# Two-layer graph attention: comparing and masking VectorE's tiles in one operation

### What is the reference?

```python
# layer 1 (one head):  x = layernorm(x + elu(softmax(where(adj, leaky(s1+s2), -9e15)) @ (x @ W)))
# layer 2:
x_proj = einsum('bnd,hdf->bhnf', x, W)                       # 8 heads, 16 features each
e = leaky_relu(e_src[..., :, None] + e_dst[..., None, :], 0.2)
e = e + (softplus(beta_tilde) * log(adj + 1e-6))[:, None]
e = where(adj > 0, e, neg_inf)
h = einsum('bhij,bhjf->bhif', softmax(e, -1), x_proj)
x = layernorm(x + concat_heads(h) @ W_out.T)
```

### What does the change do?

VectorE's tiles no longer go through `C`. One `scalar_tensor_tensor` per tile compares the row of scores with the tile's bounds (0 or 1) and multiplies by the mask byte, and writes the byte into `Hm`. It waits for the same buffer as the mask did. The int32 mask then covers only tiles 0 to c0 - 1, those of ScalarE. The separate VectorE compare, which ran one head ahead, is gone, and with it the two that ran inside layer 1's last step.

```diff
@@ step of layer 1, last batch
                     table_max(b - 2)
-                    compare(0, 0)
                     tables(b - 2)
-                    compare(0, 1)
                     proj(b - 1, True)
                     table_max(b - 1)
-                    dve.wait_ge(out_ps, BS)
                     mask(0, 0)
@@
-            def compare(b, h):
+            def mask(b, h):
                 n = b * H + h
+                c0 = scalar_chunks(b, h)
                 dve.wait_ge(srow_ld[h % 4], (b * 2 + h // 4 + 1) * 16)
                 if h % 4 == 0:
                     dve.wait_ge(cmpq_ld[h // 4], (b + 1) * 16)
-                if not (isinstance(b, int) and n < NC):
-                    dve.wait_ge(hm_ok, n - NC + 1)
-                for c in range(scalar_chunks(b, h), NT):
-                    last = v.tensor_scalar(C[h % NC][:, c, :], srow[h % 4][:], cmpq[h // 4][:, h % 4, 1, c:c + 1], None,
-                                           ALU.is_gt)
-                last.then_inc(ccmp_v, 1)
-
-            def mask(b, h):
-                n = b * H + h
-                dve.wait_ge(ccmp_a, n + 1)
-                dve.wait_ge(ccmp_v, n + 1)
                 if not (isinstance(b, int) and n < 2):
                     dve.wait_ge(hd_ps, n - 1)
-                v.scalar_tensor_tensor(Hm[h % 2][:].rearrange("p t n -> p (t n)").bitcast(I32),
-                                       C[h % NC][:].rearrange("p t n -> p (t n)").bitcast(I32), EDGE_SHIFT,
-                                       Gt[:].rearrange("p t n -> p (t n)").bitcast(I32),
+                else:
+                    dve.wait_ge(out_ps, BS)
+                for c in range(c0, NT):
+                    last = v.scalar_tensor_tensor(Hm[h % 2][:, c, :].bitcast(U8), srow[h % 4][:],
+                                                  cmpq[h // 4][:, h % 4, 1, c:c + 1], Gt[:, c, :].bitcast(U8),
+                                                  ALU.is_gt, ALU.mult)
+                last.then_inc(ccmp_v, 1)
+                dve.wait_ge(ccmp_a, n + 1)
+                v.scalar_tensor_tensor(Hm[h % 2][:, 0:c0, :].rearrange("p t n -> p (t n)").bitcast(I32),
+                                       C[h % NC][:, 0:c0, :].rearrange("p t n -> p (t n)").bitcast(I32), EDGE_SHIFT,
+                                       Gt[:, 0:c0, :].rearrange("p t n -> p (t n)").bitcast(I32),
                                        ALU.logical_shift_left, ALU.bitwise_and).then_inc(hm_ok, 1)
@@ step of layer 2
-                    if not (is_last(b) and h == H - 1):
-                        compare(*((bb, hh + 1) if hh + 1 < H else (b + 1, 0)))
                     mask(bb, hh)
                     if h >= 2:
                         parts(b, h - 2)
```

### What does the profiler show before the change?

The page is one execution under the profiler, slowest core; times in us unless marked ns, Lnnn a source line. Parts: engine busy times, 40 slices in busy tenths (PEclk is TensorE's granted clock), DMA queues, the critical chain, the costliest instruction groups (busy, mean ns, idle before and its releaser), DMA issues.

```text
span 704.2 us, 24734 instructions
## 1 busy us (share of the span) xinstructions
PE 583.9 (83%) x10612; PEld 558.8 (79%) x10612; DVE 610.2 (87%) x1017; ACT 561.0 (80%) x648; POOL 245.2 (35%) x204
## 2 busy tenths in 40 slices
PE   3768798998898877497897987997997987997963
PEld 3468798898887777397897987997997987997962
DVE  2975788898995699869999999899999999899862
ACT  3856976697683698599999998998998997999600
POOL 5000310220222206146442671742652671655401
PEclk9889999999997999899999998998999998999996
DMA  6700023113206121323242242242252242241021
GB/s 218 219 1 1 13 78 93 47 45 91 62 2 185 33 94 48 107 96 94 92 150 71 90 143 88 85 150 69 88 155 83 76 152 93 86 132 62 3 61 30
DMA packets 57058, 61.35 MB, mean 87 GB/s; under 512 B 5760, under 2 KB 47744, under 8 KB 56960
## 3 DMA queue, kind: packets, MB, share of 16 engines
q1 hardware_dynamic: 39200, 50.90, 22.9%
q10 hardware_dynamic: 17760, 8.95, 4.7%
HBM read 50.66 MB, written 8.65 MB: 84 GB/s over the span
## 4 chain that ended last, share of the span: by engine, by line
DVE 32%; PE 12%; issue 10%; ACT 7%; DVEq 1%; POOLq 0%; ACTq 0%; POOL 0%
DVE Hm L948 11%; DVE C L938 10%; ACT C L572 7%; DVE Sb L977 6%; PE HH L1250 4%; DVE yout L1010 2%; PE HH L1252 2%; PE OUT L1250 1%; DVE Sb L988 1%; DVE Sb L989 1%; PE OUT L1252 1%; DVE stats L803 1%; PE XT L1259 1%; PE HH L1248 1%; PE HH L1269 1%
## 5 line engine op out<-in xcount | busy, mean ns | idle before, releaser
L572 ACT ACTIVATE C<-srow,cmpq 128x1024 uint8<-128x1024 f32 x363 | 378.9, 1138 | 0.7 <-ACT es_row L545 0.7
L948 DVE SCALAR_TENSOR_TENSOR Hm<-C,Gt 128x2048 int32<-128x2048 int32 x64 | 158.3, 2473 | 16.6 <-PE HH L1252 7.7
L1250 PE MATMUL HH<-V,Hm 128*128 128x102 bf16 x2048 | 146.5, 216 | 0.0
L448 POOL TENSOR_TENSOR V<-xp,BD 128x272 f32 (+1 forms) x64 | 77.2, 1227 | 193.6 <-PE HH L1252 174.7
L1250 PE MATMUL OUT<-V,Hm 128*128 128x102 bf16 x2048 | 137.6, 209 | 0.0
L1115 PE MATMUL OUT<-hA,Pt 128*128 128x129 f32 x1024 | 129.5, 283 | 6.8 <-DVE hp L822 6.8
L938 DVE TENSOR_SCALAR C<-srow,cmpq 128x1024 uint8<-128x1024 f32 x149 | 132.5, 935 | 0.1
L1115 PEld LDWEIGHTS OUT<-hA,Pt 128*128 128x128 f32 x1024 | 124.7, 198 | 8.7 <-issue 6.4
L1250 PEld LDWEIGHTS HH<-V,Hm 128*128 128x128 fp8e4 x2048 | 115.7, 100 | 0.0
L1250 PEld LDWEIGHTS OUT<-V,Hm 128*128 128x128 fp8e4 x2048 | 108.4, 97 | 0.2
L1252 PE MATMUL HH<-V,GtN 128*128 128x51 bf16 x2048 | 96.9, 188 | 0.0
(11 more groups left out here) (156 smaller groups left out, 732.1 us busy)
## 6 DMA issues: line engine op xcount, KB each, us to landing
srow<-es_scratch SPq DMA_DIRECT2D x64, 512.0 KB, 3.8
xin<-in_x_dram SPq DMA_DIRECT2D x8, 512.0 KB, 6.4
Pt<-in_adj_dram SPq DMA_DIRECT2D x8, 512.0 KB, 6.1
xres<-in_x_dram SPq DMA_DIRECT2D x8, 512.0 KB, 5.5
xres<-x_scratch ACTq DMA_DIRECT2D x8, 512.0 KB, 6.7
out_dram<-yout ACTq DMA_DIRECT2D x8, 512.0 KB, 3.6
x_scratch<-x1b SPq DMA_DIRECT2D x7, 512.0 KB, 3.8
cmpq<-cmps SPq DMA_DIRECT2D x16, 32.0 KB, 3.4
```

Source lines behind the costliest of these rows:

```text
L448: last = pool.tensor_tensor(v[:, :, e, :, 0].rearrange("p t (k f) -> p t k f", k=2), xp[:, :, bass.ds(n + e, 1), :].to_broadcast([P, NT, 2 ...
L572: last = a.activation(C[h % NC][:, c, :], srow[h % 4][:], ACT.Sigmoid, scale=STEEP, bias=cmpq[h // 4][:, h % 4, 0, c:c + 1])
L948: v.scalar_tensor_tensor(Hm[h % 2][:].rearrange("p t n -> p (t n)").bitcast(I32), C[h % NC][:].rearrange("p t n -> p (t n)").bitcast(I32), ...
L1250: mm(o, Hm[h % 2][:, c, t * P:(t + 1) * P], hi[:, c, :], start=False, stop=False)
```

### What were the times without the change?

| | before |
|---|---|
| time, median of 3 | 704.29 us |
| profiled execution: time / span | 705.98 / 704.2 us |
| TensorE (matmul) busy | 583.9 us, 83% |
| VectorE busy | 610.2 us, 87% |
| ScalarE busy | 561.0 us, 80% |
| GpSimd busy | 245.2 us, 35% |
| granted TensorE clock, mean | 0.94 |

### Did it help?

Change in run time: +7.8%.

| | before | after |
|---|---|---|
| time, median | 704.86 us (4 runs) | 759.63 us (4 runs) |
| ratio to before, 95% interval | | 1.0777 [1.0741, 1.0812] |
| span of the profiled execution | 704.2 us | 758.7 us |
| VectorE busy | 610.2 us | 655.0 us |
| VectorE not busy (span - busy) | 94.0 us | 103.7 us |

The kernel is slower by 54.8 us. Of the 54.5 us in the spans, 44.8 are VectorE's busy time and 9.7 its idle time.

What follows compares the result with a forecast made beforehand. VectorE was taken to bound layer 2. The sum was 704 + 3 (exchange) + 16 (GpSimd's stretching) + 5 (start of layer 2) + 1 (later waiting) = 729 us, lowered to 726 for less stretching of the masks; range 708 to 740.

Steps and rivals of the forecast that it cites:

- VectorE bounds layer 2, so added work goes into the end: Layer 2: VectorE works 49.5 of 50 us, ScalarE 47.2, so VectorE time added per head goes almost whole into the end.
- Price of the new operation: VectorE's 149 tiles: 1.22 us each, 181.8 us, like line 798; stretched by GpSimd to about 1.33 us, +16 us.
- The mask saves its share: The 64 masks on VectorE: dropping VectorE's 149 of 512 tiles removes 46.1 of 158.3 us.
- fall away from the masks in turn: VectorE's masks: part of GpSimd's stretching will go, so the forecast is 726 us instead of the sum of 729.
- What the compare's place is worth: Layer 2 start: head 0 +3.6 us, head 1 +1.5 us; later, waiting for the head two before, nothing to 5, taken as 1.
- The rival: New VectorE operation: byte output makes it 1.08 us beside GpSimd, 21 us back, near 698 us; faster by over 0.5% given 0.10.

### Why was the prediction wrong?

**The main cause.** The change makes the kernel slower by 54.8 us (704.86 to 759.63) for two reasons that act almost independently. The larger is VectorE's occupation: with the new operation kept one head ahead, as the old compare was, the kernel took 740.14 us, +35.3, with VectorE busy 42.0 us longer. The smaller is the place: with only the old compare moved behind the wait for the table buffer it took 726.49 us, +21.6, with VectorE's idle time 20.4 us longer and its work 2.4 us shorter. The changed kernel, which has both, lies 19.5 us above the run with the new operation one head ahead and 33.1 us above the run with the old compare moved.

**What the prediction said,** 726 us in a range of 708 to 740. It had the direction right, but +21 us where +54.8 came; the time lies outside the range.

*VectorE bounds layer 2, so added work goes into the end.* Right. VectorE was fullest before and after, and 42.0 us more work (the new operation one head ahead) cost 35.3 us. Leaving the mask operand out of the new operation, in the changed kernel's order, took 83.4 us off these operations and 61.2 us off the time, down to 698.38 us.

*Price of the new operation, 1.22 us alone and 1.33 on average.* Nearly right: 202.7 us / 149 = 1.36 us, +70.2 us over the compares where the prediction had 65 (49 + 16). Without GpSimd's preparation of the values it was 183.5 / 149 = 1.23. The layer 1 operation of the same form (78.1 / 64 = 1.22 us) was a good yardstick. The tier table of the Trainium skill, page "VectorE: DVE Perf Modes", section "The perf-mode tier table", puts float32 work on one SBUF tensor at twice the base rate and on two tensors at the base rate, and the page's errata section gives (N + 151) / 0.96 ns for a float32 addition of two tensors: worked out for 1024 elements, an estimate of 1.22 us. The runs agree for this operation too, which reads float32 and bytes and writes bytes: 1.23 us with the mask operand, and 105.6 / 149 = 0.71 us for the compare with one source, both without GpSimd's preparation of the values.

*The mask saves its share, 149 of 512 tiles, 46.1 us.* **This is the first step that failed.** It saved 27.7, which is 18.4 us less. Two things were wrong. The 158.3 us contained GpSimd's stretching: without GpSimd's preparation of the values the mask fell only from 146.4 to 106.5 us, 39.9 (the share of tiles would have been 42.6, so a little of each mask's time does not shrink with its tiles either). The other 12 us is stretching that moved. GpSimd starts when a head ends on TensorE, and that is also when VectorE may begin on the next table. In the kernel before, the compare bore most of the stretching (26.9 us of it, 132.5 - 105.6; the mask 11.9, 158.3 - 146.4); in the changed one the mask bears 24.1 us (130.6 - 106.5) and the new operation 19.2 (202.7 - 183.5). The prediction saw the stretching and charged 16 us for the new operation, and then hoped that part would "fall away from the masks in turn"; the opposite happened. The whole toll went from 38.8 to 43.3 us. With the new operation one head ahead the split was another (215.3 and 117.6 us) and the sum the same: 332.9 against 333.3 us, where the prediction's terms made 310. With the old operations the sum did depend on the place a little: 290.8 us one head ahead, 283.8 behind the wait. Undisturbed prices would have given most of the added work at once: 149 x (1.23 - 0.71) - 39.9 = +38 us, against the 42.5 measured in these two groups.

*What the compare's place is worth: 5 us at the start of layer 2 and 1 us later on.* **The second step that failed.** Moved by itself the compare cost 21.6 us. In its trace the combined heads of the first batch of layer 2 are written at 333.8 us instead of 326.0, and those of the last batch at 703.2 instead of 684.6: 7.8 us come in the first batch and 10.8 us in the seven after it, about 1.5 us each. That 7.8 lies near the 5 predicted is luck. The prediction meant heads 0 and 1, and counted 4 tiles of VectorE for head 0 where the kernel has 3; the tables of these two heads were complete only 0.9 and 0.3 us later with the old compare moved, and 2.3 and 2.6 us later in the changed kernel, and the rest of the 7.8 came with heads 2 to 7. With the old compare moved, 28.7 us of idle stood in front of the compares and 6.7 in front of the masks; in the kernel before it was 0.1 and 16.6 us. TensorE has to end the head two before. VectorE used to fill that time with the compare; the moved compare waits, and from the second batch on all eight waits of more than 1 us (15.5 us together) come right behind a head with one tile for VectorE, which leaves too little to fill it.

In numbers, from the prediction's sum of 729: the mask 18.4 us too little, the new operation 5 us too little, the compare's place some 15 us too little. With these it would have been 767, against the 759.6 measured. The remainder is about what the added work did not cost (35.3 us of time for 42.0 of work) and what the two causes have in common (56.9 against 54.8).

*The rival, a byte output that makes the operation 1.08 us even beside GpSimd,* did not occur: 1.23 us without GpSimd's preparation of the values, 1.36 with it.

**Stays open.** In the run with only the compare moved, how the 20.4 us of added idle divide is known in part: the idle in front of compares and masks grew from 16.7 to 35.4 us, and 6.7 of it is the mask waiting for the compare right in front of it, which the changed kernel does not have. So the place in the change itself may be worth less than 21.6 us; read on top of the new operation it is 19.5. The granted clock's mean fell from 0.94 to 0.908 in the changed kernel, where TensorE idles more between heads (153.9 us in all instead of 120.3), and to 0.932 with only the compare moved, where TensorE was busy 6.7 us longer for the same work; it was not tried by itself. VectorE's busy time accounts for 44.8 of the 54.5 us of span by itself, so a slower TensorE can stand behind no more than the 9.7 us of idle.

### What carries over to other kernels?

- Merging a one-tensor operation into a two-tensor one can cost more than the operation saved: here 0.71 us of compare and 0.27 us of mask per tile became 1.23 us. Compare the undisturbed durations, read from stretches in which the other engine is idle, and add the stretching by the other engine once, as a toll on the sum: it moved from one operation to another with their order, while the total over compare and mask stayed between 32 and 43 us in all four kernels measured (old or new operation, in either place).
- Before an operation is moved behind a wait, ask what the engine will do while it waits. Work that does not need the awaited buffer can fill the wait; here the place of the compare alone was worth 3% of the kernel (21.6 of 704.9 us).
- An experiment for each half of a change (new operation in the old place, old operation in the new place) costs two runs, and the sum of their effects, here 56.9 us against 54.8, shows whether much else is at work. Look for what each half brings of its own, as the mask's 6.7 us of waiting here.

### What did the runs show of the hardware?

GpSimd and VectorE stretch each other, with each of VectorE's three operations on the tables (the compare, the mask and the new one), but not with every operation. The GpSimd operations on 544 elements (lines 455 and 456) took 1.16 and 1.14 us at 453 us of the kernel before, where VectorE ran its statistics of a layer norm, and 1.47 and 1.48 us at 475 us, beside compares and a mask. In the changed kernel, at 509 us, they took 1.99 us beside the new operation and 2.00 us beside it and the mask; the two instructions of the new operation took 3.45 us instead of the 2.47 without GpSimd. The lines of the kernel before:

```profile
453.01 1.16 POOL L455 TENSOR_TENSOR V<-V 128x544 f32<-128x544 f32 x1
454.24 1.14 POOL L456 TENSOR_TENSOR V<-V 128x544 f32<-128x544 f32 x1
...
474.65 1.47 POOL L455 TENSOR_TENSOR V<-V 128x544 f32<-128x544 f32 x1
476.20 1.48 POOL L456 TENSOR_TENSOR V<-V 128x544 f32<-128x544 f32 x1
```

The Trainium skill, page "SBUF — State Buffer", section "SBUF: two separate sides", describes one port pair for both engines that is held for a whole instruction, and names VectorE's operations in a two-port mode and those with two SBUF inputs. The traces agree in that the compare with one source and the two operations with two sources all stretch, and all recover when GpSimd's preparation of the values is left out: 0.89 to 0.71 us, 1.36 to 1.23 us, and 2.47 to 2.29 us for the full mask.
